# Two of four streams mixed on TensorE, the last mean from row sums, x kept centred, and GpSimd's last pieces held back

**Trace summary.** The page is one execution under the profiler, slowest core; times in us unless marked ns, Lnnn a source line. Parts: engine busy times, 40 slices in busy tenths (PEclk is TensorE's granted clock), DMA queues, the critical chain, the costliest instruction groups (busy, mean ns, idle before and its releaser), DMA issues. The chain is left out here.

```text
span 282.1 us, 3775 instructions; the slowest of 8 cores (277.9 to 282.1 us)
## 1 busy us (share of the span) xinstructions
PE 252.7 (90%) x1312; PEld 209.6 (74%) x1312; DVE 169.0 (60%) x484; ACT 140.1 (50%) x273; POOL 127.5 (45%) x77
## 2 busy tenths in 40 slices
PE   7799999999999999999999687970598999969995
PEld 6798999997898898888895436970244876446795
DVE  1677336445697675773435788888888634860221
ACT  3678755352487776867787283123343224512120
POOL 8254673183075454543440012969898100970000
PEclk9999999999999999999999755555599999986999
DMA  6994340039000000000000495599861156000001
GB/s 152 293 304 147 113 131 1 0 100 341 7 0 2 0 0 3 0 0 2 0 0 3 137 300 178 179 289 311 263 200 35 51 210 192 0 0 2 0 0 29
DMA packets 9834, 28.06 MB, mean 99 GB/s; under 512 B 1448, under 2 KB 4080, under 8 KB 9432
## 3 DMA queue, kind: packets, MB, share of 16 engines
q1 hardware_dynamic: 9816, 27.83, 31.6%
HBM read 27.62 MB, written 0.20 MB: 99 GB/s over the span
## 5 line engine op out<-in xcount | busy, mean ns | idle before, releaser
L482 POOL TENSOR_TENSOR a_early<-a_p,a_early 128x400 fp32r<-128x400 f32 (+1 forms) x31 | 35.5, 1145 | 46.8 <-ACT a_early L593 46.6
L661 DVE TENSOR_REDUCE a_maxima<-ps 100x1 f32<-100x384 f32 (+1 forms) x64 | 34.7, 555 | 13.4 <-PE ps L801 12.4
L602 ACT ACTIVATE a_p<-ps 128x400 f32<-128x400 f32 (+1 forms) x52 | 26.1, 502 | 17.1 <-PE ps L134 16.5
L1077 POOL TENSOR_TENSOR t_halves<-t_raw,t_halves 128x1024 fp32r<-128x1024 f32 (+2 forms) x9 | 22.7, 2548 | 19.3 <-ACT t_halves L1103 19.3
L593 ACT ACTIVATE a_early<-a_p 128x400 fp32r<-128x400 f32 (+1 forms) x52 | 27.4, 529 | 0.0
L1345 PE MATMUL ps<-t_raw 128*128 128x512 f32 x32 | 15.5, 648 | 12.0 <-DVE t_factors_u L1213 12.0
L801 PE MATMUL ps<-a_k_hi,a_q_hi 96*100 96x384 f32 (+1 forms) x64 | 22.1, 348 | 0.3 <-DVE a_maxima L661 0.2
L1345 PEld LDWEIGHTS ps<-t_raw 128*128 128x128 f32 x32 | 6.6, 211 | 20.1 <-DVE t_factors_u L1213 12.1
L645 DVE TENSOR_TENSOR a_k_lo<-ps,a_k_hi 96x384 fp32r<-96x384 f32 (+3 forms) x24 | 13.4, 558 | 13.1 <-ACT a_k_hi L526 13.0
L463 POOL TENSOR_TENSOR a_wq_lo<-a_raw,a_wq_hi 128x1536 fp32r<-128x1536 f32 x4 | 14.0, 3509 | 15.4 <-ACT a_wq_hi L561 15.4
L132 PE MATMUL ps<-a_wkv_hi,a_early 128*128 128x384 f32 (+2 forms) x58 | 20.2, 349 | 0.0
(11 more groups left out here) (263 smaller groups left out, 659.8 us busy)
## 6 DMA issues: line engine op xcount, KB each, us to landing
a_raw<-in_wqT SPq DMA_DIRECT2D x4, 768.0 KB, 6.1
a_raw<-in_woT SPq DMA_DIRECT2D x1, 3072.0 KB, 11.6
t_rows<-in_ctx SPq DMA_DIRECT2D x5, 512.0 KB
t_raw<-in_ctxT SPq DMA_DIRECT2D x3, 722.0 KB, 4.3
t_raw<-in_wgT SPq DMA_DIRECT2D x3, 688.0 KB, 6.1
a_raw<-in_ctxT SPq DMA_DIRECT2D x8, 192.0 KB, 7.4
t_raw<-in_wdT SPq DMA_DIRECT2D x1, 1536.0 KB, 6.9
t_rows<-in_wuT SPq DMA_DIRECT2D x2, 688.0 KB, 5.6
```

Source lines behind the costliest of these rows:

```text
L482: nc.gpsimd.tensor_tensor(p_lo[0:n, g % P_RING, :], p[0:n, g % P_RING, :], p_hi[0:n, g % P_RING, :].bitcast(F32), ALU.subtract).then_inc(p ...
L602: nc.scalar.activation(p[0:n, g % P_RING, :], ps[0:n, SCORE_BANKS[g % S_BANKS], 0:GT], ACT.Exp, scale=scale).then_inc(exp_done, 1)
L661: nc.vector.tensor_reduce(maxima[:, i * G + g, c:c + 1], ps[0:T, turn_bank(use), 0:CHUNKS[c][1]], AX.X, ALU.max).then_inc(rough_max, 1)
L1077: nc.gpsimd.tensor_tensor(low, of, high.bitcast(F32), ALU.subtract).then_inc(piece_lo, 1)
```

**Old kernel.**

| what | before |
|---|---|
| time, median of 3 | 283.84 us |
| the profiled execution, its own time | 283.91 us |
| its span, slowest core (all: 277.9 to 282.1) | 282.1 us |
| busy PE / DVE / ACT / POOL | 252.7 / 169.0 / 140.1 / 127.5 us |
| mean granted clock of TensorE, all cores | 0.909 to 0.921 |
| Sinkhorn's chain ends | 216.9 us |
| last weighing product ends | 247.5 us |
| first gate product starts | 252.8 us |

**Reference program.**

```python
x = x + tanh(g_xattn[0]) * xattn0(layernorm(x), ctx, Wq, Wk, Wv, Wo)     # 16 heads, keys from ctx and x
x = x + tanh(g_ffn[0])   * streams(layernorm(x), ...)                    # below
x = x + tanh(g_xattn[1]) * xattn1(layernorm(x), ctx, Wq, bq, Wk, bk)     # one head, attends over ctx (1444 x 512)
x = x + tanh(g_ffn[1])   * ((silu(h @ WgT) * (h @ WuT)) @ WdT)           # h = layernorm(x), 1376 hidden

def streams(x, ...):              # x as 4 streams of 128 columns
    x_norm = rms_norm(x)
    H_res = sinkhorn_log(x_norm @ W_res.T + base)      # 50 steps on a 4 x 4 matrix for each row
    H_res = (1 - g) * I + g * H_res
    y = einsum('btnc,btn->btc', x, softmax(x_norm @ W_pre.T + base_pre)) @ W_branch
    x_mixed = einsum('btij,btjc->btic', H_res, x)
    return x_mixed + einsum('btc,btn->btnc', y, H_post)
```

**Modification.**

1. After Sinkhorn VectorE mixes streams 0 and 1 only. Streams 2 and 3 are accumulated by TensorE in one bank: a product of the identity with the base, then for each of eight entries a product of a diagonal matrix (the identity times that column of the mixing matrix; five built by ScalarE, three by GpSimd) with a stream. The norm reads that bank directly, in two halves. The unit products beside it go from 18 to 4, 6 and 4 in three places.
2. `rows` gets a first column with the row's sum, taken by ScalarE (`sum_rows`), so that the weighing product gives the sum of the weighed rows too. From these sums VectorE makes `shift`, the change of the mean; the weighed groups are added to the centred `xn`, not to x; ScalarE subtracts the shift from each half before the last group is added. Each half is turned on its own, between the products; x is rebuilt by ScalarE later (`x_kept`). Statistics for the scale are taken after the low parts of x are out.
3. GpSimd does the last three of the six w_down pieces after `x_lo`; its wait for the small biases moves from before the first piece to before the fourth.

```diff
-WARM_START, WARM_MIX, WARM_NORM = 6, 18, 7
+WARM_START, WARM_MIX, WARM_STATS, WARM_TURN = 6, 4, 6, 4
@@ GpSimd
-                pool.wait_ge(small_in, 32)
-                nc.gpsimd.tensor_tensor(bias_product[:, :], bq1[:, :], bk1[:, :], ALU.mult).then_inc(product_ready, 1)
                 for i in range(len(PIECES)):
+                    if i == STAGE_SLOTS:
+                        pool.wait_ge(small_in, 32)
+                        nc.gpsimd.tensor_tensor(bias_product[:, :], bq1[:, :], bk1[:, :], ALU.mult).then_inc(product_ready, 1)
+                    if i == REST_PIECE:
+                        pool.wait_ge(x_lo_ready, 2)
                     if i == DOWN_PIECE:
-                        ... (four operations that mix stream 3)
+                        for n in range(len(pair_diags) - POOL_DIAGS, len(pair_diags)):
+                            i_, j = pair_diags[n]
+                            nc.gpsimd.tensor_scalar(diag_place(n), s.ident[0:T, 0:T], sink[:, i_, j:j + 1], None, ALU.mult).then_inc(pool_diag_ready, 1)
@@ ScalarE
+                def sum_rows(i):
+                    order = row_groups.index(i)
+                    act.wait_ge(rows_in[order % ROW_SEMS], 16 * (order // ROW_SEMS + (2 if i == DOWN_PIECE else 1)))
+                    for f in range(*ROW_TILES[i]):
+                        n = FT[f][1]
+                        tile = rows[0:n, f, ROW_AT:]
+                        nc.scalar.activation(tile, tile, ACT.Copy, accum_out=rows[0:n, f, 0:1]).then_inc(row_sums_ready, 1)
                 for i in range(DOWN_PIECE):
                     high_piece(i)
+                    if i in ROW_TILES:
+                        sum_rows(i)
...
+                        act.wait_ge(sunk, 1)
+                        for n in range(len(pair_diags) - POOL_DIAGS):
+                            i, j = pair_diags[n]
+                            nc.scalar.activation(diag_place(n), s.ident[0:T, 0:T], ACT.Copy, scale=sink[:, i, j:j + 1]).then_inc(act_diag_ready, 1)
...
+                sum_rows(DOWN_PIECE)
...
+                act.wait_ge(shift_left, 1)
+                for h in range(2):
+                    half = s.xn[:, h * HALF:(h + 1) * HALF]
+                    nc.scalar.activation(half, half, ACT.Identity, bias=shift[:, :]).then_inc(halves_left, 1)
+                for h in range(2):
+                    act.wait_ge(s.rows_turned, 4 + h)
+                    nc.scalar.activation(x_hi[:, 2 * h:2 * h + 2, :], turned_half(h), ACT.Copy).then_inc(x_hi_ready, 1)
                 s.estimate_root(act, s.mv[:, 1:2], s.eps[:, :], s.var_ready, 4, 8)
-                act.wait_ge(s.rows_turned, 4)
-                nc.scalar.activation(x_hi[:, :, :], s.turned(ROW_BANK), ACT.Copy).then_inc(x_hi_ready, 1)
+                nc.scalar.activation(s.x[:, :], s.xn[:, :], ACT.Identity, bias=kept_mean[:, :]).then_inc(x_kept, 1)
@@ VectorE
                 for j in range(STREAMS):
-                    for i in range(STREAMS - 1):
+                    for i in range(PAIR):
...
-                s.count_halves()
-                s.centre_halves(dve, 2, 3)
+                s.count(nc.vector.bn_stats(s.stats[:, 0, :], s.x[:, 0:HALF]))
+                dve.wait_ge(pair_mixed, 1)
+                s.count(nc.vector.bn_stats(s.stats[:, 1, :], pair_sum))
...
+                nc.vector.tensor_scalar(s.xn[:, 0:HALF], s.x[:, 0:HALF], s.mv[:, 0:1], None, ALU.subtract).then_inc(s.rows_ready, 1)
+                nc.vector.tensor_scalar(s.xn[:, HALF:D], pair_sum, s.mv[:, 0:1], None, ALU.subtract).then_inc(s.rows_ready, 1)
...
-                for c, bank in enumerate(SUM_BANKS):
-                    ... (x += gain * bank, twice; then the two halves of the last group, with statistics)
-                s.centre_halves(dve, 3, 4, ff_scale_ready)
+                s.count(nc.vector.tensor_scalar(mean_gains[:, :], gains[:, :], -1.0 / D, None, ALU.mult))
...
+                for c in range(NSB - 1):
+                    ... (shift from row_sum(c); both halves of xn += gain * part(c, h))
+                dve.wait_ge(weighed, last + 1)
+                nc.vector.scalar_tensor_tensor(out=shift[:, :], in0=row_sum(last), scalar=mean_gains[:, last:last + 1], in1=shift[:, :],
+                                               op0=ALU.mult, op1=ALU.add).then_inc(shift_left, 1)
+                for h in range(2):
+                    dve.wait_ge(halves_left, h + 1)
+                    dve.wait_ge(weighed, last + 1 + h)
+                    nc.vector.scalar_tensor_tensor(out=halves[h], in0=part(last, h), scalar=gains[:, last:last + 1], in1=halves[h],
+                                                   op0=ALU.mult, op1=ALU.add).then_inc(s.rows_ready, 1)
+                ... (x_lo in halves, then kept_mean, statistics, the scale)
@@ TensorE
+                pe.matmul(pair_sum, s.ident[0:T, 0:T], s.x[:, HALF:D], start=True, stop=False)
                 pe.wait_ge(sunk, 1)
                 s.keep_clock(pe, ROW_BANK, WARM_MIX)
+                for n, (i, j) in enumerate(pair_diags):
+                    ... (wait for its diagonal)
+                    mm = pe.matmul(pair_sum[:, (i - PAIR) * SW:(i - PAIR + 1) * SW], diag_place(n), xn_streams[:, j, :], start=False,
+                                   stop=n == len(pair_diags) - 1)
+                mm.then_inc(pair_mixed, 1)
...
-                s.turn_rows(pe, 2, ROW_BANK)
+                s.keep_clock(pe, COMBINE_BANKS[1], WARM_STATS)
+                ... (the four transposes, two behind each half of xn)
+                s.keep_clock(pe, COMBINE_BANKS[1], WARM_TURN)
...
-                for h, bank in enumerate(LAST_BANKS):
-                    weigh(2, bank, slice(h * HALF, (h + 1) * HALF))
-                s.keep_clock(pe, TURN_BANKS[0], WARM_NORM)
-                s.turn_rows(pe, 3, ROW_BANK)
+                weigh(2, 0, range(TG)).then_inc(weighed, 1)
+                weigh(2, 1, range(TG - 1))
+                turn_half(0)
+                weigh(2, 1, range(TG - 1, TG)).then_inc(weighed, 1)
+                ... (first_gate: products of half 0's high part, turn_half(1), half 0's low part, then half 1)
```

More of the change, by code:

```diff
@@ L118 @@
 RAW_SLOTS, STAGE_SLOTS, SLOT_TILE = 2, 3, 9
+ROW_AT, ROW_SEMS = 1, 2
 DOWN_PIECE = PIECES.index(("down", 0))
+REST_PIECE = DOWN_PIECE + 3
 LATE_PIECE = DOWN_PIECE + RAW_SLOTS
@@ L912, in later_stages @@
         w_down_hi, w_down_lo = (halves[:, i * NK * CTX:i * NK * CTX + NFC * D].rearrange("p (f d) -> p f d", d=D) for i in range(2))
-        rows = s.rows = sb("rows", [128, NF, D])
+        rows = s.rows = sb("rows", [128, NF, ROW_AT + D])
         ones = sb("ones", [128, 128])
@@ L930, in later_stages, with diag_place @@
         branch, y = sb("branch", [T, STREAMS, SW]), sb("y", [T, SW])
-        stream_terms = branch
+        PAIR = STREAMS // 2
+        pair_diags = [(i, j) for j in range(STREAMS) for i in range(PAIR, STREAMS)]
+        def diag_place(n):
+            held = xT[0:T, :, :].rearrange("p k t -> p (k t)") if n < NK else branch[:, :, :].rearrange("p n c -> p (n c)")
+            return held[:, n % NK * T:(n % NK + 1) * T]
         mixer = sb("mixer", [T, 2])
@@ L942, in later_stages @@
         qbk, bank_max, sums = sb("qbk", [T, 1]), sb("bank_max", [T, NSB]), sb("sums", [T, NSB])
-        tops, bank_bias, shifts, parts, gains = (sb(n, [T, NSB]) for n in ("tops", "bank_bias", "shifts", "parts", "gains"))
-        top_bias, total, recip = (sb(n, [T, 1]) for n in ("top_bias", "total", "recip"))
+        tops, bank_bias, shifts, parts, gains, mean_gains = (sb(n, [T, NSB]) for n in ("tops", "bank_bias", "shifts", "parts", "gains", "mean_gains"))
+        top_bias, total, recip, shift, kept_mean = (sb(n, [T, 1]) for n in ("top_bias", "total", "recip", "shift", "kept_mean"))
         gate = p[:, 0:FF]
         hT_hi, hT_lo = ([w[:, c, 0:BANK // 128 * T].rearrange("p (i t) -> p i t", t=T) for c in range(NFB)] for w in (gate_hi, up_hi))
-        small_in, rows_in, w1_in, late_in, sunk, pool_mixed, ff_scale_ready = (
-            sem(n) for n in ("small_in", "rows_in", "w1_in", "late_in", "sunk", "pool_mixed", "ff_scale_ready"))
+        small_in, w1_in, late_in, sunk, pair_mixed, ff_scale_ready = (
+            sem(n) for n in ("small_in", "w1_in", "late_in", "sunk", "pair_mixed", "ff_scale_ready"))
+        rows_in = [sem("rows_in%d" % i) for i in range(ROW_SEMS)]
+        row_groups = list(ROW_TILES)
+        row_sums_ready, shift_left, halves_left, x_kept = (
+            sem(n) for n in ("row_sums_ready", "shift_left", "halves_left", "x_kept"))
         ones_ready, mean_ready, logits_done, branch_done, branch_ready = (
@@ L954, in later_stages @@
             sem(n) for n in ("z_ready", "e_ready", "preset", "shift_ready", "start_ready", "logs_ready", "entries_ready", "pp_inverted", "pp_ready", "pool_chain"))
[L955 to L956 removed]
+        mixer_diag_ready, pre_diag_ready, post_diag_ready, y_done, y_ready, base_done, last_base_ready, act_diag_ready, pool_diag_ready = (
```

(122 more changed lines are left out.)

32 lines of the change are left out of this document (19 added, 13 removed).

**Estimate beforehand.** It took the path as serial at VectorE's mixing after Sinkhorn and from the last weighing product to the first gate product. Savings of 0.5 + 4.2 + 2.4 x 0.67 - 0.4, about 5.9 us, gave 277.9 us, range 275.6 to 280.9.

**Effect.** Run time went up by 2.2%.

The changed kernel takes 289.55 us (median of five runs, 288.47 to 290.91) against 283.84 us before. The ratio is 1.022, 95% interval 1.0186 to 1.0253 (the two medians alone give 1.020): slower by about 2%. Executions in which the cores of one die showed a lower granted clock and took some per cent longer are left out of all ratios and of the medians given for the experiments. The profiled execution took 289.81 us. Its cores span 279.5 to 288.0 us, where those of the kernel before lay within 277.9 and 282.1; the time is that of the slowest, core 2.

What follows compares the result with a forecast made beforehand.

Steps and rivals of the forecast that it cites:

- Mixing half the streams on TensorE saves 0.5 us, as the bank should be ready in time.: After Sinkhorn: four of twelve VectorE operations go, 1.1 us; unit products hold the next product back a little; 0.5 us booked.
- The row sums load ScalarE by 10 us beside Sinkhorn, where it has room.: Beside Sinkhorn: the row sums add some 10 us to ScalarE, which has room there; no loss booked.
- The early start of GpSimd's first pieces: Beside Sinkhorn, where the row sums load ScalarE: GpSimd's first pieces were to start earlier; no separate gain booked.
- The way to a slower kernel: Row sums hold up weight pieces, GpSimd's diagonals come some 10 us after Sinkhorn, clock low in scores: about 288 us; slower 0.04.
- The last norm starts the gate 4.2 us sooner.: Last norm, from weighing's end to the first gate product, 5.3 us before: halves overlap the weighing, gate starts 4.2 us sooner.
- 2.49 us of centring beside GpSimd: Last norm: 2.49 of the 5.3 us before the gate are centring beside GpSimd, which took 0.49 us after Sinkhorn.
- The clock stays up over the gate, two in three.: First twelve gate products: the low clock costs 2.4 us; most is saved with gaps under a microsecond, chance two in three.

**Why the prediction was wrong.**

The main cause of the slowdown: the transfer queue, which brings in the weights in pieces, waits for ScalarE's row sums. Two semaphores serve six groups of context rows, so the queue may issue the third group only when the first group's sums are made, and the weight pieces behind it in the same queue wait too. The second gate piece was issued at 194.3 instead of 187.6 us, although the queue had been 8 us ahead before it; GpSimd ended its last up piece at 223.5 instead of 216.3 us, and its diagonals, and with them the middle norm, came behind that. With four semaphores in place of two, and every sum still made ("the queue freed" below), the ratio to the kernel before fell from 1.022 to 1.005.

Point by point:

- *Mixing half the streams on TensorE saves 0.5 us, as the bank should be ready in time.* This step failed. I priced ScalarE's diagonals and the products, but not when GpSimd is free to build its three: it does them behind the last up piece. VectorE waited 6.1 us for the bank, TensorE's granted clock fell to 0.51 in that wait and stayed there until 232.0 us, and the first product behind the norm started 9.0 us later than before instead of 0.5 sooner: 5.3 us by the late diagonals, 3.0 by the low clock, 0.7 by the unit products ahead of the turn and of the product. Even with the queue freed nothing is saved here: on the slowest core the norm's aggregate starts 3.65 us after the mixing matrix is begun, against 4.32 before, but the product starts 2.66 us after the aggregate, against 1.94, as twelve unit products stand ahead of the turn and eight ahead of the product. No run takes these away.
- *The row sums load ScalarE by 10 us beside Sinkhorn, where it has room.* True of the engine's time: ScalarE was busy for 150.5 us against 140.1, and leaving out the summing alone, waits kept, brought the ratio only from 1.022 to 1.017. But the diff also has a wait of the transfer queue on these sums, which I had not seen. That ScalarE has room says nothing of a queue that waits for it in order. The early start of GpSimd's first pieces, which I counted on for slack, was spent in that wait.
- *The way to a slower kernel: the row sums hold up the weight pieces, the diagonals come late and the clock is low, about 288 us.* This is what happened in the main, at 289.55 us: GpSimd began its diagonals 6.6 us behind the mixing matrix (223.53 against 216.90). The clock was low elsewhere than I had said, over the middle norm's unit products and turn (0.51 to 232.0 us), and back at 0.99 over the scores. I had thought of this case and not worked out when the sums are made; the chance of a slower kernel, 0.04, was too small. The code that makes it happen was in the change and not in my sum.
- *The last norm starts the gate 4.2 us sooner.* Mis-sized. From the first product behind the middle norm to the first gate product the slowest core took 27.4 us against 29.8, 2.3 us saved; with the queue freed it is 28.2 us in the mean of the cores against 29.1 before, 0.9 us saved. I had read 2.49 us of centring beside GpSimd as the price of that contention and counted it as gone; but GpSimd's first three down pieces still ran while VectorE made the gains. The gains, 100 x 3 elements, took 1.90 us (1.91 before), and the new operation behind them, the mean gains, 2.27 us, for which my sum had left about 0.5. With all six down pieces behind the low parts of x they took 0.29 and 0.17 us, the gate started 24.7 us behind that product on all eight cores, 4.4 us sooner than the mean of before (29.1), and the kernel became faster than before, 0.981 (0.972 to 0.9901). The Trainium skill, SBUF — State Buffer, section on who interferes with whom, says that VectorE and GpSimd share one pair of ports under an exclusive lock, held for a whole instruction, and that `tensor_scalar` can enter the modes that need it. By that rule the traces agree: both operations shrink when GpSimd rests, while `tensor_scalar` on one column took 0.14 to 0.27 us beside it in the kernel before.
- *The clock stays up over the gate, two in three.* This failed: on the slowest core it was 0.53 over the first gate products, and 0.50 with the queue freed. TensorE idled 2.6 and 3.9 us ahead of the turn, as it waited for the late gains, and the change had taken the unit products from that place. With the queue freed and 28 of them put back, and nothing else moved, the clock stood at 1.00, the way from the first gate product to the end fell from 28.5 us or more to 27.3 at most on every core, and the ratio from 1.005 to 0.990. The Trainium skill, TensorE: Matmul & The Clock Gate, section on what is actually happening, has the clock as one that idleness throttles and activity releases, which these two runs bear out.

So the design pays once two waits are gone, the queue's on the row sums and VectorE's beside GpSimd's pieces: then the kernel is 1.9% faster than before. As written, it tied GpSimd's diagonals, and through them the middle norm, to a queue that waits for a by-product.

**What to carry to other kernels.**

Read the waits that a change adds to a transfer queue as closely as its work: a queue issues in order, and a wait on a by-product (here the row sums, which free a semaphore that several groups of rows share) holds back every transfer behind it. When a contended operation is removed, look which others run beside the same partner and whether a new one joins them, because a 0.17 us operation can cost 2.3 us there. Unit products may go from a gap only when a trace shows the gap closed.

**What the runs showed of the hardware.**

- VectorE's `tensor_scalar` on 100 x 3 beside GpSimd's 2.1 to 2.4 us `tensor_tensor`: 1.9 to 2.3 us, against 0.17 and 0.29 us on every core with GpSimd idle. In the changed kernel both ended within 0.03 us of the end of a GpSimd piece. The same operation on 100 x 1, beside GpSimd, was not held up (0.14 to 0.27 us in the kernel before).
- A value of the granted clock between its two levels: 0.81 over the last 20 us, on cores 0 and 1 with the queue freed (the other six stayed at 1.00), and on cores 4 to 7 in a run in which GpSimd's wait for the small biases was moved back as well. Gate and up products started 0.263 us apart there and 0.233 us apart at 1.00. The Trainium skill, TensorE: Matmul & The Clock Gate, section on seeing it yourself, tells of a limiter that takes a whole die to 13/16 of the clock once three of its cores run dense products. The value agrees, and so does the die in the second run; that two cores alone show it in the first does not. No run here settles what brings it on.
- The slowest core is not the typical one: in the changed kernel the spans lay 8.5 us apart (279.5 to 288.0), with GpSimd at rest 1.2 us (274.5 to 275.7). In the changed kernel the start of TensorE's products with the small biases spreads over 3.2 us (174.2 to 177.4), the end of GpSimd's last up piece over 4.3 us (219.2 to 223.5), and the first product behind the middle norm over 7.2 us (224.9 to 232.0): from the norm's aggregate to that product the earliest cores took 2.7 us, the latest, at the low clock, 5.6.
